# Fetching one half pair of embedding rows from SyncE, row by row, in place of one gather of POOL

## The diff under test

Pair 12 (BY_ROW) of the second half of the last tile is no longer gathered by POOL. SyncE reads the two indices of each of the 64 samples into two registers and starts one DMA of one row (64 fp32) for each, 128 in all. It does 5 samples ahead of the first tile's relayout, 24 ahead of the second's, 24 ahead of the third's and 11 ahead of the last's. In the list of steps the pair fetched by rows changes places with pair 11, so that a gathered half pair is the last step. PE waits for all 128 rows before it transposes that pair.

```diff
     SPLIT = 5
+    BY_ROW = PAIRS - 1
+    ROW_PARTS = [(0, 5), (5, 29), (29, 53), (53, 64)]
     WHOLE = PAIRS - SPLIT
-    STEPS += [(TILES - 1, j, h) for h in range(2) for j in range(WHOLE, PAIRS)]
+    STEPS += [(TILES - 1, j, 0) for j in range(WHOLE, PAIRS)]
+    STEPS += [(TILES - 1, j, 1) for j in (*range(WHOLE, PAIRS - 2), BY_ROW, PAIRS - 2)]
@@ SyncE
+            def fetch_rows(first, stop):
+
+                for i in range(first, stop):
+                    sample = QUADS * (i // (QUADS // 2)) + QUADS // 2 + i % (QUADS // 2)
+                    regs = [sp.alloc_register(f"row{i}_{f}") for f in range(2)]
+                    sp.load(regs, index[sample:sample + 1, TILES - 1, 2 * BY_ROW:2 * BY_ROW + 2])
+                    for f in range(2):
+                        which = sp.snap(regs[f], min_val=0, max_val=NF * VOCAB - 1)
+                        at = P // 2 * f + i
+                        sp.dma_start(emb_split[at:at + 1, SPLIT + BY_ROW - WHOLE, :],
+                                     table_rows[bass.DynSlice(which, 1), :]).then_inc(rows_by_sp, 16)
+                        sp.free_register(regs[f])
+
+            sp.wait_ge(index_ready, 3)
             for t in range(TILES):
+                fetch_rows(*ROW_PARTS[t])
 
                 sp.wait_ge(dots_by_dve, 2 * GROUPS * (t + 1))
                 sp.wait_ge(dots_by_act, 2 * GROUPS * (t + 1))
@@ POOL
                     u = SPLIT * half + i
+                    if half == 1 and j == BY_ROW:
+                        continue
@@ PE, transpose_pair
-                    pe.wait_ge(gathered_split[u], 16)
+                    if half == 1 and j == BY_ROW:
+                        pe.wait_ge(rows_by_sp, 16 * P)
+                    else:
+                        pe.wait_ge(gathered_split[u], 16)
```

More of the change, by code:

```diff
@@ L226, in recommender_kernel @@
         split_ready = sem("split_ready")
+        rows_by_sp = sem("rows_by_sp")
         warmed = sem("warmed")
```

## The computation

```python
x = num                                   # (512, 256)
for w, b in bot: x = leaky(x @ w + b)     # 256 -> 512 -> 256 -> 128
emb = vmap(lambda t, i: t[i])(tables, cat)            # 26 tables (25000, 64)
sp = einsum('fbe,fep->fbp', emb, proj_w) + proj_b[:, None, :]
feats = concatenate([x[None], sp]).transpose(1, 0, 2) # (512, 27, 128)
inter = einsum('bne,bme->bnm', feats, feats)[:, TRIU] # 351 products
out = concatenate([inter, num], 1)
for w, b in top[:-1]: out = leaky(out @ w + b)        # 607 -> 512 -> 256
return sigmoid(out @ top_w2 + top_b2)
```

## Where the time went without the edit

| | |
|---|---|
| time, median of 3 runs | 157.01 us (156.78 to 157.9) |
| profiled execution: its time, its span | 156.48 us, 154.7 us |
| busy PE, PE weight load | 123.8 us (80%), 83.2 us (54%) |
| busy POOL | 100.8 us (65%) |
| busy VectorE, ScalarE | 57.6 us (37%), 40.6 us (26%) |
| whole gathers of POOL (L349) | 94, mean 950 ns |
| half-pair gathers of POOL (L358) | 10, mean 968 ns |

### Its profile

One profiled execution on the slowest core, in us unless ns is written; L12 is line 12 of the kernel. 1 busy time (PEld: TensorE's weight loads), 2 busy tenths in 40 slices (PEclk: granted clock), 3 DMA queues, 4 the chain that ended last, 5 costly groups with the idle time before them and its releaser, 6 DMA issues.

```text
span 154.7 us, 3996 instructions
## 1 busy us (share of the span) xinstructions
PE 123.8 (80%) x1610; PEld 83.2 (54%) x1610; DVE 57.6 (37%) x139; ACT 40.6 (26%) x127; POOL 100.8 (65%) x112
## 2 busy tenths in 40 slices
PE   0569799759986864997569669997796899989983
PEld 0434344325444643786356448775553675759871
DVE  1182462432223671135144412164451235453131
ACT  3003312232242540102324210113531013453112
POOL 4777777777777777777777777777777777500000
PEclk9999999999999998579955555799999999995999
DMA  4998756444563246333243353232245411200400
GB/s 117 260 195 185 166 71 77 55 48 51 47 159 28 33 37 85 27 30 25 26 31 27 31 90 26 26 30 24 32 30 88 30 32 23 31 5 4 68 0 1
DMA packets 11241, 9.10 MB, mean 59 GB/s; under 512 B 3262, under 2 KB 8679, under 8 KB 11223
## 3 DMA queue, kind: packets, MB, share of 16 engines
q0 software_dynamic: 3360, 3.45, 25.5%
q1 hardware_dynamic: 7063, 4.35, 13.5%
q10 hardware_dynamic: 800, 1.05, 2.0%
HBM read 7.85 MB, written 0.00 MB: 51 GB/s over the span
## 4 chain that ended last, share of the span: by engine, by line
PE 34%; POOL 33%; issue 13%; DMA 11%; DVE 3%; ACT 2%; SPq 1%; POOLq 1%; ACTq 0%
POOL emb L349 27%; PE ps_h L630 17%; DMA emb<-in_L_rec_tables_dram,index 6%; POOL emb_split L358 6%; PE ps_p L615 5%; PE ps_h L683 3%; PE ps_t L605 3%; PE ps_g L649 3%; DMA rows<-in_L_rec_top_w_dram 3%; DMA emb_split<-in_L_rec_tables_dram,index_split 2%; PE ps_h L670 2%; SPq L288 1%; PE ps_g L689 1%; ACT bot_pre L372 1%; POOLq L160 1%
## 5 line engine op out<-in xcount | busy, mean ns | idle before, releaser
L349 POOL DMA_INDIRECT emb<-in_L_rec_tables_dram,index x94 | 89.3, 950 | 29.2 <-issue 25.9
L513 DVE TENSOR_TENSOR feats<-ps_p,cols 128x256 f32<-128x256 f32 (+1 forms) x57 | 26.8, 470 | 55.1 <-PE ps_p L615 53.3
L615 PE MATMUL ps_p<-embT,wp 64*128 64x128 f32 (+1 forms) x228 | 30.6, 348 | 3.3 <-DVE feats L513 3.3
L615 PEld LDWEIGHTS ps_p<-embT,wp 64*128 64x128 f32 x228 | 19.4, 206 | 16.3 <-issue 10.2
L605 PE MATMUL ps_t<-ident,emb 128*128 128x128 f32 x47 | 15.7, 334 | 15.0 <-DMA emb<-in_L_rec_tables_dram,index 10.8
L391 ACT COPY embT<-ps_t 128x128 f32<-128x128 f32 x47 | 12.5, 265 | 43.3 <-PE ps_t L605 43.0
L670 PE MATMUL ps_h<-inter,wt 128*128 128x128 f32 (+1 forms) x128 | 21.3, 323 | 0.0
L670 PEld LDWEIGHTS ps_h<-inter,wt 128*128 128x128 f32 (+1 forms) x128 | 18.7, 225 | 2.5 <-issue 1.1
L605 PEld LDWEIGHTS ps_t<-ident,emb 128*128 128x128 f32 x47 | 7.2, 153 | 23.6 <-DMA emb<-in_L_rec_tables_dram,index 15.5
L649 PE MATMUL ps_g<-feats 128*32 128x27 f32 x1024 | 14.7, 207 | 1.5 <-issue 1.5
L526 DVE COPY dots<-ps_g 32x216 f32<-32x216 f32 x32 | 11.9, 372 | 9.5 <-PE ps_g L649 8.7
(11 more groups left out here) (41 smaller groups left out, 64.1 us busy)
## 6 DMA issues: line engine op xcount, KB each, us to landing
emb<-in_L_rec_tables_dram,index POOLq DMA_INDIRECT x94, 3.4
wp<-in_L_rec_proj_w_dram SPq DMA_DIRECT2D x2, 416.0 KB, 7.2
num<-in_r_num_dram ACTq DMA_DIRECT2D x1, 512.0 KB, 4.2
wb<-in_L_rec_bot_w_dram ACTq DMA_DIRECT2D x1, 512.0 KB, 5.1
wb<-in_L_rec_bot_w_dram SPq DMA_DIRECT2D x1, 512.0 KB, 9.0
wt0n<-in_L_rec_top_w_dram SPq DMA_DIRECT2D x1, 512.0 KB, 4.5
wt<-in_L_rec_top_w_dram SPq DMA_DIRECT2D x1, 512.0 KB, 4.4
inter<-dots SPq DMA_DIRECT2D x8, 64.0 KB, 2.5
```

The source lines that it names most:

```text
L349: nc.gpsimd.indirect_dma_start(emb[:, f, :], None, table_rows, bass.IndirectOffsetOnAxis(ap=index[:, t, f:f + 1].bitcast(u32), axis=0),).t ...
L513: nc.vector.tensor_tensor(by_sample(t)[:, :, qs, 2 * j + 1:2 * j + 3], ps_p[:, :, 0:QUAD * count].rearrange("p f (g q) -> p g q f", g=QUAD ...
L615: last = nc.tensor.matmul(ps_p[:, f, 0:count], wp[part, j, :], embT[part, k % 2, 0:count], start=True, stop=True)
```

## On the chip

Change in run time: +21.9%.

The changed kernel takes 191.09 us (median of 4, 190.69 to 191.8) against 157.45 us measured beside it. The ratio of the fast runs is 1.2186, 95% interval 1.2123 to 1.2249; the two medians give 1.2137, inside it. The profiled execution took 190.69 us with a span of 188.9 us; the span before was 154.7 us.

A forecast was written before the change was run, and what follows sets the result against it. POOL's gathers were taken as the bound; one gather less saves 0.94 + 0.30 = 1.24 us, kept whole if SyncE's row fetch fits its waits: 157.0 - 1.2 = 155.8 us, range 154.8 to 163.0 us.

The forecast's parts named there:

- The price of a sample: SyncE's fetch: register load and two row transfers (0.67 us) put at 1.05 to 1.1 us a sample, load and address unpriced.
- The room itself: SyncE's waits ahead of later relayouts: longest 27.6 us, others about 24.1 us; 24 samples fit at 1.15 and 1.00 us each.
- The way to the other side: SyncE's register load dearer: at 1.3 us a sample last rows land near 145 us, about 165 us; slower by over 1%: 0.37.
- the stretch behind the rows: After the last gather's rows land: a tail of about 17.6 us that the change leaves alone.
- Late relayouts: On SyncE at 1.05 to 1.1 us a sample: third tile's relayout slips about 2 us, absorbed by PE's idle time.
- The gain of 1.24 us: POOL's gathers set the pace; one less (0.94 + 0.30 us) starts the last gather and the tail 1.24 us earlier.

## Afterwards

### Why the prediction was wrong

**The main cause: a fetched sample costs 1.63 us of SyncE's queue, and 64 of them do not fit into the time that SyncE has.** Each sample is a register load and two row transfers, in order on one queue. 104 us of such work cannot be done in the 92 us between the last weight transfer at 42 us and about 134 us, when the last rows had to be under way, even without the relayouts that stand in the same queue. Two of the three waits of about 24 to 28 us were each given 39 us of work. The last row was issued at 166.6 us and PE could transpose that half pair at 168.03 us, where the step in its place was transposed at 135.78 us before: 32.25 us later. The rest of the 34.2 us of span is the stretch behind it, 20.9 us in place of 18.9.

**Step by step.** *The price of a sample*, taken as 1.05 to 1.1 us, is the step that failed. The prediction had 0.67 us for two rows, from small weight transfers that hold constant addresses, and for the load and the address it took what the waits left over: the term was sized by the room that had to hold it, and by no row. The trace shows 0.89 us for two rows with their address work and gaps, and 0.74 us for the load, which is as much as three of the row transfers (0.25 us). The room itself was read rightly, 27.6 us ahead of the second tile's relayout and about 24 us ahead of the third's, or 1.15 and 1.00 us a sample; no run has a price between 0.84 and 1.63 us, so where the loss begins was not measured. With one load for each part in place of one for each sample a sample took 0.84 us (20.2 us for 24), and the kernel ran in 157.22 us (ratio 1.0023 to the kernel before, 0.9991 to 1.0055): the whole loss went with the load, while all 128 row transfers stayed. With 43 samples at the full price, in parts cut to fit the waits, it ran in 156.9 us (ratio 0.9987, 0.9948 to 1.0027), and SyncE still waited 16.2 us in all for the products. Splitting each load in two raised the sample to 1.95 us and the time to 209.11 us, within a microsecond of 59 samples times the difference.

*The way to the other side* was the dearer register load, given as 165 us at 1.3 us a sample. The mechanism was the right one and its size too small; and the forecast's range ended at 163.0 us, below even this rival's time. With 1.64 us in its sum (the measured starts are 1.63 to 1.64 us apart) the relayouts of the second and third tile start at 99 and 142 us, the last rows are issued at 163 us and the time is about 185 us. Measured were 101.5, 145.3 and 166.6 us, and 191.09 us. Of the 6 us between, 3.6 us lie ahead of the last row's issue, 1.7 us of them in the first tile's relayout, which came later than before. Most of the rest lies in the stretch behind the rows, which took 20.9 us in place of 18.9 us and which the prediction took as unchanged.

*Late relayouts* looked like the bigger harm, since PE waited 31.2 us for them and only 2.6 us for the rows. But they added nothing to the loss that the late rows set: with the relayouts started from ScalarE's queue and the rows back to back none of these 31.2 us was left, and yet the kernel still took 173.56 us, and PE stood 11.5 us for the rows instead. The 17.5 us that came back are about the 17.9 us by which the last row landed earlier (150.05 in place of 167.99 us). Relayouts and rows shared one queue, and whichever stood behind was late. What late relayouts alone would cost, with the rows there in time, no run shows.

*The gain of 1.24 us*, one gather's busy and issue time, was also wrong by about half. With the half pair brought by two early block transfers and nothing else on SyncE the ratio was 0.9962 (0.9933 to 0.9992), 0.6 us. The prediction followed POOL's gathers through the chain of waits, which names one chain even where a second one is almost as long. In the kernel before, PE had waited only 0.5 us, once, for a half pair to land, and from 120 to 137 us it was busy 15.80 of 17.00 us (length, busy us of PE, weight load, VectorE, ScalarE and POOL, then clock, DMA share and GB/s):

```profile
120.00:137.00 17.00, 15.80 (x233) 11.81 (x232) 7.41 (x20) 5.31 (x24) 11.00 (x12) 1.00 0.24 27
```

With the gather gone PE waited for no half pair, and its own work in the last tile, in order, became the chain (in the last 7.8 us of it, up to 138 us, 2.9 us are matmuls that only keep PE busy). In the two runs where the fetch fitted, with one load for each part and with 43 samples, PE waited for no half pair either, but not even 0.6 us of gain was measured. Whether the loads and row transfers took it is left open: the intervals of these runs meet or overlap with that of the run without a fetch by rows.

*The clock of PE* accounts for some of the 2.0 us by which the last stretch grew. After its wait of 2.58 us for the rows PE had a granted clock of 0.50 (1.2 GHz) from 168.0 to 174.6 us; in the kernel before, after a wait of 0.57 us, it had 0.51 from 139.4 to 142.9 us only. PE was busy 1.3 us longer in that stretch with no more matmuls. The two half-pair transposes behind the wait took 0.42 us each where they took 0.30 us before, and the mean granted clock of the whole stretch was 0.83 against 0.91:

```profile
168.03:188.90 20.87, 16.67 (x220) 12.69 (x220) 5.13 (x15) 4.99 (x16) 0.00 (x0) 0.83 0.09 14
...
135.78:154.70 18.92, 15.37 (x226) 12.50 (x220) 5.88 (x18) 5.19 (x17) 0.00 (x0) 0.91 0.10 15
```

The first of these stretches is of the changed kernel, the second of the one before, each from the transpose of the second-last half pair to the end, with the columns as above.

### What to carry to other kernels

An idle engine's queue is a budget in microseconds: before work is put into its waits, price every instruction of the new loop, the ones that count as no engine's busy time too. If no row shows the price of one of them and the budget holds only at the lowest guess, the forecast should lean on the budget not holding. And what an engine's relief is worth is read from how long the next engine waits for it at that place (0.5 us here, where 0.6 us was measured), not from the relieved engine's cadence (1.24 us).

### What the runs showed of the hardware

A register load from SBUF on SyncE took 0.50 us for one register and 0.74 us for two (medians), and SyncE issued nothing while one ran: its next instruction starts 0.03 us behind the load's end. The Trainium skill, in "DMA: Bandwidth & Descriptors", section "Latency and other measured facts", puts the floor of a tensor_load at about 600 ns. These runs are below it for one register (439 ns the shortest) and above it for two, and the measurement decides. An estimate by that page's figure, with the 0.67 us that the prediction had for two row transfers, is 0.6 + 0.67 = 1.27 us a sample, above the 1.00 to 1.15 us that the waits held.

A row transfer of 256 bytes with its address in a register kept SyncE for 0.25 us, and about 0.45 us (half of the 0.89 us of a sample) with its address work (0.044 and 0.029 us) and the gaps of 0.03 to 0.05 us between instructions. One gather of 128 rows kept POOL for 1.24 us, 0.94 us and 0.30 us of issue; the same number of rows kept SyncE's queue for 104 us.
